# Order of PE's two matmul groups in the slots of the aggregation passes: a graph kernel on one core

### What is the reference?

```python
# layer 0: messages of 100000 edges, summed by target (col = dst)
ef  = (relu(edge_attr @ We1 + be1) @ We2 + be2) * sigmoid(ts @ Wt + bt)
msg = relu(concat([x[src], ef]) @ Wn1 + bn1) @ Wn2 + bn2
x   = layernorm(x + segment_sum(msg, dst) + x)
# layer 1: two rounds of a mean over neighbours
for Wr, br, Wo in layers:                      # two rounds
    agg = segment_sum(h[src], dst) * inv_deg   # h = x at first
    h   = agg @ Wr + br + h @ Wo               # relu after the first round
x = layernorm(x + h)
```

### Which lines change?

In each slot PE now uses the tiles of unit l-1 first and makes the tiles of unit l afterwards. Nothing else is moved: the sum of the gathered group still stands first in the slot, and no semaphore, buffer or other engine's program is altered.

```diff
@@ in dense_gathers(ph), def slot(l), PE's program
                         last.then_inc(proj[ph]["product"], 1)
-                    make_tiles(ph, l)
                     if l > 0:
                         use_tiles(ph, l - 1)
+                    make_tiles(ph, l)
                     if l % 5 == 0 and h < 2 * NCH:
                         pe.wait_ge(proj[ph]["in0"], 32 * (h // 2 + 1))
```

### What did one profiled run look like?

How to read it: one execution, slowest core, us unless ns; L and a number is a source line. 1 busy time by engine, 2 the same in 40 slices (tenths; PEclk the granted TensorE clock), 3 DMA queues, 4 the chain that set the end, 5 groups by cost and what they waited for, 6 DMA issues and landing times.

```text
span 2146.4 us, 41933 instructions
## 1 busy us (share of the span) xinstructions
PE 1686.8 (79%) x11487; PEld 1357.1 (63%) x11487; DVE 1459.5 (68%) x4702; ACT 928.4 (43%) x1960; POOL 1604.0 (75%) x1631
## 2 busy tenths in 40 slices
PE   4799898899899998999767877785446787878544
PEld 4687777777777777777655655564445565655543
DVE  5777676766676877777687777774437767667443
ACT  1465555555565666666533333332113333333110
POOL 7677777777777777777677777777767777777775
PEclk8799999999999999999979999997658999999665
DMA  6354444444444444445222222212223222221222
GB/s 179 97 140 135 126 133 133 125 133 132 126 136 134 135 130 132 137 122 148 80 73 60 58 59 58 60 52 68 76 58 86 68 68 67 68 68 51 69 77 58
DMA packets 161152, 210.11 MB, mean 98 GB/s; under 512 B 33406, under 2 KB 110163, under 8 KB 160987
## 3 DMA queue, kind: packets, MB, share of 16 engines
q0 software_dynamic: 50688, 103.91, 18.9%
q1 hardware_dynamic: 110298, 104.36, 16.4%
HBM read 195.30 MB, written 12.83 MB: 97 GB/s over the span
## 4 chain that ended last, share of the span: by engine, by line
PE 29%; POOL 23%; issue 21%; DMA 13%; DVE 9%; ACT 3%; DVEq 2%; POOLq 0%; SPq 0%; ACTq 0%
POOL rows L580 22%; DMA rows<-table,idx 12%; PE bank L955 10%; PE bank L992 4%; PE bank L998 4%; PE bank L985 3%; PE bank L1128 2%; PE bank L914 2%; DVE onehot L1301 1%; DVE efT L1439 1%; DVEq L1311 1%; PE bank L977 1%; PE bank L953 1%; DVE rank L1344 1%; ACT tw L659 1%
## 5 line engine op out<-in xcount | busy, mean ns | idle before, releaser
L580 POOL DMA_INDIRECT rows<-table,idx x1584 | 1562.7, 987 | 512.5 <-issue 433.2
L955 PE MATMUL bank<-onehot,rows 128*128 128x128 f32 x1600 | 276.9, 326 | 320.9 <-DMA rows<-table,idx 245.0
L955 PEld LDWEIGHTS bank<-onehot,rows 128*128 128x128 f32 x1600 | 238.2, 228 | 377.0 <-DMA rows<-table,idx 212.2
L778 ACT CAST abuf<-bank 128x384 bf16<-128x384 f32 x588 | 238.9, 494 | 307.0 <-PE bank L1115 305.2
L1301 DVE TENSOR_SCALAR onehot<-iota,dst_rel 128x128 f32<-128x128 f32 x1584 | 353.8, 302 | 24.4 <-DMA out<-done_rows 12.3
L1128 PE MATMUL bank<-abuf,x 128*128 128x384 bf16 x1176 | 291.3, 330 | 0.3 <-ACT abuf L778 0.3
L652 ACT ACTIVATE msg<-msg 128x512 f32<-128x512 f32 x196 | 123.6, 631 | 385.5 <-DVE msg L1432 385.1
L1319 DVE TENSOR_TENSOR sums<-sums,bank 128x128 f32 (+1 forms) x396 | 138.2, 349 | 205.4 <-PE bank L955 177.4
L1432 DVE TENSOR_TENSOR msg<-bank,rows 128x512 f32<-128x512 f32 x196 | 135.0, 689 | 208.0 <-PE bank L998 124.8
L998 PEld LDWEIGHTS bank<-wn,efT 128*128 128x128 f32 x1568 | 206.0, 192 | 94.9 <-issue 94.1
L659 ACT ACTIVATE tw<-tsb,cols 128x512 f32<-128x512 f32 x196 | 257.9, 1316 | 0.1
(11 more groups left out here) (170 smaller groups left out, 2223.1 us busy)
## 6 DMA issues: line engine op xcount, KB each, us to landing
tsb<-in_edge_weight SPq DMA_DIRECT2D x196, 256.0 KB
rows<-table,idx POOLq DMA_INDIRECT x1584
ea<-in_edge_attr SPq DMA_DIRECT2D x196, 128.0 KB
table<-done_rows SPq DMA_DIRECT2D x19, 448.0 KB, 3.1
xs<-table SPq DMA_DIRECT2D x14, 448.0 KB
own<-table SPq DMA_DIRECT2D x7, 448.0 KB
x_rows<-in_x SPq DMA_DIRECT2D x6, 448.0 KB, 6.5
out<-done_rows SPq DMA_DIRECT2D x6, 448.0 KB, 3.0
```

The source lines that it names most:

```text
L580: nc.gpsimd.indirect_dma_start(rows[:, u, j, :], None, table[ph][:, :], bass.IndirectOffsetOnAxis(ap=idx[:, u, j:j + 1], axis=0)).then_inc ...
L778: last = nc.scalar.copy(abuf[:, n % 2, k, :], frm[:, 0:AW])
L955: last = nc.tensor.matmul(ps_s[:, 0:WN], data[:, j, :], oh[:, j, :], start=(j == 0), stop=(j == TPG - 1))
```

### How long did it take before?

| what | value |
|---|---|
| time, median of 3 | 2149.33 us (2144.66 to 2278.61) |
| time of the profiled execution | 2148.18 us |
| span of its profile | 2146.4 us |
| granted TensorE clock, mean | 0.916 |
| busy over the span: PE, DVE, POOL, ACT | 1686.8, 1459.5, 1604.0, 928.4 us |
| L580 POOL, gathers, x1584 | 1562.7 us busy, mean 987 ns |
| L1128 PE, use of tiles, x1764 | 291.3 + 193.5 us busy |
| L778 ACT, copies of tiles, x588 | 238.9 us busy, mean 494 ns |
| L955 PE, sums of gathered rows, x1600 | 276.9 us busy, 320.9 us idle before them |

### What was expected?

The prediction took POOL's gathers, 5.2 us per group of four, to pace the slots. From 2149.3 us it added 0 for steady slots and about 2 for the ends, giving 2151 us, range 2139 to 2170.

### Did it help?

Change in run time: +0.8%.

| what | before | after |
|---|---|---|
| time, median of 6 | 2145.19 us | 2159.9 us (2156.61 to 2167.29) |
| ratio, with its 95% interval | | 1.008 (1.0054 to 1.0107) |
| profiled execution, span | 2148.18, 2146.4 us | 2160.22, 2158.5 us |

A forecast was written before the change was run, and what follows sets the result against it.

The forecast's parts named there:

- POOL paces the slots: Both stretches: POOL's gathers, 1.28 to 1.30 us each, set the slot at 5.2 us per group of four; PE mostly waits.
- the order alone does not hurt a steady slot: Steady slots: work is only reordered, none added or removed, so the change in time there is 0.
- the loop make, copy, use, make: PE and ACT in each slot: some 4.6 us without the wait for rows, still under 5.2 us.
- POOL's lead absorbs nearly all: POOL runs nearly three groups, some 12 us, ahead of what it needs from PE, absorbing nearly all added lateness.
- one or two microseconds more for each late slot: Phase 1, where DVE also inverts degrees: its lateness holds up sums one or two microseconds more each time.
- about 2 us at the ends of the phases: After the last unit of a phase: about 2 us more.
- way to slower: Loop, every fifth slot's projection work and late masks exceed POOL's 5.2 us by 0.3 us over 144 slots: 2195 us; slower 0.06.
- way to faster: Gathers disturbed less by DVE's shifted masks, some 0.1 us a slot: 2135 us; chance of over 2% faster 0.03.

### Why the prediction held in its range and was short by some 15 us

**The forecast and the figure.** The prediction was 2151 us, 2 us above the kernel before, in a range of 2139 to 2170. Measured were 2159.9 us, 0.8% or some 17 us above the kernel before by the ratio of the two, 15 us by their medians. The time lies in the range because the range was wide, and because the kernel before came out at 2145.19 us where the prediction had started from 2149.3; the cost itself was put seven to eight times too small.

**The main cause.** In phase 1 PE and DVE no longer recovered from their late slots. From the end of a group's gathers to the addition of its sum there were 3 us in steady slots before; after the change there were up to 20.1 us in the slots and 22.4 in the last, and in the end POOL, whose lead this uses up, was held by PE for 6.1 us. In the kernel before, PE waited 52.8 us for rows between 1070 and 1460 us, the slots of phase 1; in the changed one it did not wait for them at all. Taking away either part of the cause brought the time back with the new order left as it was: DVE's reciprocals cut to a seventh gave a ratio of 1.0001 to the kernel before, ACT's copy of the tiles cut to a third of its columns gave 1.0009, against 1.008 for the change itself. What these two edits would give in the old order was not measured; there POOL was never held, so it can only be what they spare in longer gathers or outside the slots.

**Right: POOL paces the slots, and the order alone does not hurt a steady slot.** The forecast was that the copy is ready when the use wants it, the loop make, copy, use, make being 4.6 us against POOL's 5.2. The trace has 4.51 us in a slot of phase 1. There PE is behind the rows, so the copy is not ready: PE waited for it 0.83 us in that slot and 63.4 us in all. In phase 2, with DVE's mask rewritten so that it holds no gather, the slots took 366.3 us in the new order and 366.2 in the old. This holds for that kernel; in the change as made phase 2 took 5.0 us longer, all of it in longer gathers.

**Wrong in size: the lateness, and that POOL's lead absorbs nearly all.** The prediction gave one or two microseconds more for each late slot, about 2 us at the ends of the phases, and 2 us for the sum; about 17 were measured. It counted each lateness by itself and did not ask how long it takes to make good. DVE's inversion of the degrees (5.75 us of reciprocal each) comes every tenth slot. A loop of 4.5 us in slots of 5.2 gives back 0.7 us a slot, less the projection's work, and before the ten slots are over the next inversion has come. From the second inversion on each one set the additions back by 4.2 to 5.7 us in the changed kernel, and the nine slots behind it gave back 2.5 to 6.6; in the kernel before the step was about as large, 4.4 to 4.9 us, but was made good each time. At the same place of each round of ten, it was 9.7, 11.2, 11.3, 12.4 and 15.0 us from a group's gathers to the addition of its sum, where the kernel before was back at about 3 each time. The lead of nearly three groups, which the prediction put at 12 us, was there, but lateness was paid into it until it was gone.

**Missed: a copy that moved behind another.** ACT copies the turned rows for the projection only after the tiles of the same slot. As these are now made last, PE waited 17.8 us in the slots of phase 1 for a copy for which it never waited before. With that copy put ahead of the tiles' in the changed kernel, the wait was gone and the ratio 1.0044 instead of 1.008, with intervals that just overlap. The prediction named "the projection work of every fifth slot" only in its way to slower.

**Missed, though named with the other sign: gathers disturbed by DVE's masks.** The prediction had a way to faster, by shifted masks that disturb the gathers less. They disturb them more. A gather that POOL starts while DVE runs its 128x1024 mask with two SBUF inputs takes up to 0.9 us longer, the more the earlier in the mask it starts. Before, 114 such gathers in phases 1 and 2 lost 30.8 us; after, 96 lost 41.7, since they started with some 0.57 us of the mask still to run, on average, instead of 0.40. With nothing but the masks' start moved later in the old order, the kernel took 1.0028 times as long as before, some 6 us. That is a third of the cost.

**The forecast way to slower is what happened, at less than half its price and mainly in phase 1.** It was put at 0.3 us a slot over 144 slots, 2195 us: the loop, the projection and the late masks exceeding POOL's pace. In the slots of phase 1 it was 7.5 us over 72, or 0.1 us a slot, and then 5.6 us more in the steps that follow, most of them one hold of 3.75 us right behind the last slot. Phase 2 lost 5.0 us, with no gather held.

**How the two costs hang together.** In the change as made, most of the loss shows as longer gathers (12.1 of 18.2 us of gathering time) and only 6.1 us as POOL held by PE. This does not make the mask the main cause. With the mask rewritten in both orders it hardly lengthened a gather any more, POOL ran faster, and the new order then cost 27 to 29 us instead of 17, with POOL held by PE for 28.4 us in phase 1. The likely reading is that a POOL that is slowed down asks less of PE, and so hides part of its lag. The longer gathers themselves went mostly with the lag: with the shorter copy or the shorter reciprocals they were back within about 2 us of the kernel before in sum, though the masks still waited for the later make. How the lag moves the masks to where they hold the gathers longer was not taken apart: of the 5.0 us of phase 2, where the distance stayed under 10 us in the slots, the later masks alone made 1.3 us in the old order. That part of the cause stays open.

### What carries over to other kernels?

Slack in a steady slot is not slack for the rare slot that is late: compare what one slot gives back, times the slots until the next late one, with the lateness. When work on one engine is reordered, look at what every other engine's program does behind the thing that now comes later, here ACT's second copy. And a ring of buffers that hides lateness hides it only until it is full, so follow the distance of consumer to producer over the whole phase, not in one slot.

### What did the runs show of the hardware?

A gather that POOL starts while DVE runs an instruction with two SBUF inputs (the 128x1024 mask, 0.69 to 1.05 us) ends 0.82 us after DVE's end, with a scatter of 0.01 us over most starts. Alone it takes 0.945 us, so that all but the first 0.12 us of its work seems to come after DVE's end. In one slot after the change the mask ran from 1291.15 to 1292.20 and the gather from 1291.34 to 1293.02. With the mask rewritten as four with one SBUF input (f16, 128x256, 0.28 us each), the 96 gathers started beside them in the new order were lengthened by 1.7 us in all. This bears out what the Trainium skill says in "SBUF — State Buffer", section "Who interferes with whom", that a DVE instruction with two SBUF inputs contends with a GpSimd instruction that reads SBUF. The same section infers that such an instruction does not hold up descriptor generation. These indirect DMAs, whose indices lie in SBUF, are held up all the same, and with the mask rewritten the old order became 26 us faster; whether it is the reading of the indices that waits or the making of the descriptors, no run here separates.
